# A graph network layer: deeper row and sum buffers, another order of the first loads, and factors in PSUM

**Profile.** How to read it: one execution, slowest core, us unless ns; L and a number is a source line. 1 busy time by engine, 2 the same in 40 slices (tenths; PEclk the granted TensorE clock), 3 DMA queues, 4 the chain that set the end, 5 groups by cost and what they waited for, 6 DMA issues and landing times. The chain is left out here.

```text
span 1540.5 us, 30184 instructions
## 1 busy us (share of the span) xinstructions
PE 1058.1 (69%) x6217; PEld 799.6 (52%) x6217; DVE 1098.2 (71%) x3621; ACT 719.2 (47%) x1524; POOL 1147.0 (74%) x1190
## 2 busy tenths in 40 slices
PE   0114666788878877777787788727877777777772
PEld 0103545667666666666676666524545444445541
DVE  7776666788787777868677777737777776666662
ACT  2003444566555555655555555414454544444441
POOL 7777777567777777777777777757777777777776
PEclk9999999999999999999999999858999998888886
DMA  7995454333333333333333333221111111111110
GB/s 166 368 343 157 139 157 146 95 97 104 99 101 99 95 95 94 104 90 100 93 97 99 91 97 93 75 50 42 40 39 37 38 40 34 38 38 35 38 27 20
DMA packets 130382, 146.67 MB, mean 95 GB/s; under 512 B 77396, under 2 KB 80097, under 8 KB 130118
## 3 DMA queue, kind: packets, MB, share of 16 engines
q1 hardware_dynamic: 78128, 77.98, 17.0%
q0 software_dynamic: 37632, 41.31, 12.3%
q10 hardware_dynamic: 14486, 25.90, 4.4%
HBM read 65.11 MB, written 80.48 MB: 95 GB/s over the span
## 5 line engine op out<-in xcount | busy, mean ns | idle before, releaser
L458 POOL DMA_INDIRECT prop_sums<-sm,sum_at x196 | 191.8, 979 | 71.1 <-issue 57.0
L454 POOL DMA_INDIRECT xg<-in_x_dram,src_at x196 | 187.7, 958 | 74.2 <-issue 57.3
L454 POOL DMA_INDIRECT y_all<-in_x_dram,dst_i x196 | 189.0, 965 | 59.6 <-issue 59.6
L454 POOL DMA_INDIRECT xg<-edge_rows,edge_at x196 | 185.0, 944 | 59.9 <-issue 59.3
L578 PE MATMUL p_t<-x1t,wt 128*128 128x512 f32 x196 | 110.0, 643 | 99.8 <-ACT x1t L771 99.8
L762 ACT ACTIVATE sqd<-p_e 128x512 f32<-128x512 f32 x98 | 58.5, 597 | 152.4 <-PE p_e L544 105.3
L669 PE MATMUL p_w<-xt,wt 128*128 128x512 f32 x98 | 64.8, 748 | 92.1 <-ACT xt L900 92.1
L462 POOL DMA_INDIRECT out_dram<-sm,out_at x100 | 100.5, 1005 | 30.4 <-issue 29.5
L454 POOL DMA_INDIRECT xg<-prop_sums,dst_at x100 | 96.9, 969 | 32.1 <-issue 31.8
L462 POOL DMA_INDIRECT out_dram<-vd,out_at x96 | 96.2, 1002 | 29.2 <-issue 28.9
L544 PEld LDWEIGHTS p_e<-z_w,xdt 128*128 128x128 f32 x784 | 114.6, 210 | 4.6
(11 more groups left out here) (240 smaller groups left out, 3092.3 us busy)
## 6 DMA issues: line engine op xcount, KB each, us to landing
prop_sums<-y_all SPq DMA_DIRECT2D x49, 512.0 KB, 6.0
xd<-in_x_dram SPq DMA_DIRECT2D x98, 256.0 KB
out_dram<-od ACTq DMA_DIRECT2D x98, 256.0 KB
edge_rows<-y_all SPq DMA_DIRECT2D x14, 686.0 KB, 4.5
prop_sorted<-sm SPq DMA_DIRECT2D x49, 128.0 KB, 2.0
xd<-prop_sorted SPq DMA_DIRECT2D x25, 128.0 KB, 2.2
y_all<-in_x_dram,dst_i POOLq DMA_INDIRECT x196, 4.4
xg<-in_x_dram,src_at POOLq DMA_INDIRECT x196
```

The lines of the kernel that those rows point to most:

```text
L454: nc.gpsimd.indirect_dma_start(to, None, table, bass.IndirectOffsetOnAxis(ap=index, axis=0))\
L458: nc.gpsimd.indirect_dma_start(table, bass.IndirectOffsetOnAxis(ap=index, axis=0), of, None)\
```

**Starting point.**

| | before |
|---|---|
| median time of 3 runs | 1544.2 us |
| the profiled execution's time / its span | 1542.6 / 1540.5 us |
| GpSimd busy | 1147.0 us, 74%, 1190 instructions |
| VectorE / TensorE / ScalarE busy | 1098.2 / 1058.1 / 719.2 us |
| scatters of sums L458, x196 | 191.8 us busy, 979 ns each, 57.0 us between them ("issue") |
| gathers of source features into xg L454, x196 | 187.7 us busy, 958 ns each, 57.3 us "issue" |
| gathers of edge records into xg L454, x196 | 185.0 us busy, 944 ns each, 59.3 us "issue" |
| gathers before the first phase L454, x196 | 189.0 us busy, 965 ns each, 59.6 us "issue" |

**Reference program.**

```python
x = layernorm(x + L0(x, [src, dst], edge_weight, edge_weight_n2))
x = layernorm(x + L1(x, [src, dst], edge_attr_32))
# L0: Wh = h @ W + b; sim = cosine(Wh[row], Wh[col]); base = adj * softplus(c0 * deg + c1) * (row != col)
#     scale * (c[0] * segsum(base * relu(sim) * Wh[col], row)
#              - c[1] * segsum(base * relu(-sim) * Wh[col], row) + c[2] * Wh)
# L1: h = silu([x[row], x[col], e] @ We1.T + be1); m = silu(h @ We2.T + be2); agg = segsum(m, row)
#     silu([x, agg] @ Wn1.T + bn1) @ Wn2.T + bn2
```

**Modification.** The first phase has three `xg` buffers and four `sm` buffers. GpSimd gathers two groups ahead, and scatters group i-6 behind the gathers of group i. The target numbers `dst_i` are loaded ahead of the source numbers, and the three fills of memory with zeros go from GpSimd to ScalarE. In the second phase the last step of the reciprocal root is written by two instructions, the first into the PSUM bank `p_d`; the transposed edge features go into the bank `p_e` instead, which the node network's hidden layer uses too, so that two waits are added. The second phase's four gather buffers are the three `xg` and one `zd`, and its four result buffers the four `sm`.

```diff
-        xg = [sb(f"xg{q}", [P, G, ROW + F]) for q in range(2)]
+        xg = [sb(f"xg{q}", [P, G, ROW + F]) for q in range(3)]
-        sm = [sb(f"sm{q}", [P, G, F]) for q in range(2)]
+        sm = [sb(f"sm{q}", [P, G, F]) for q in range(4)]
-        pg = [xg[0][:, :, 0:F], xg[1][:, :, 0:F]] + [a[:, 0:G * F].rearrange("p (g f) -> p g f", g=G) for a in zd]
-        res = [a[:, :, :] for a in sm] + [a[:, P:P + G * F].rearrange("p (g f) -> p g f", g=G) for a in vd]
+        pg = [a[:, :, 0:F] for a in xg] + [zd[0][:, 0:G * F].rearrange("p (g f) -> p g f", g=G)]
+        res = [a[:, :, :] for a in sm]
+        p_ef = p_e[:, 0:P]
@@ SyncE @@
+            sp.wait_ge(dst_pad, 1)
+            load_edges(sp, dst_i, dst, dst_in)
             sp.wait_ge(src_pad, 1)
             load_edges(sp, src_i, src, src_in)
             sp.wait_ge(pads_set, 1)
-            load_edges(sp, dst_i, dst, dst_in)
@@ GpSimd @@
+            nc.gpsimd.memset(dst_i[96:P, :], 0).then_inc(dst_pad, 1)
...
-            ch.step(nc.gpsimd.memset(dst_i[96:P, :], 0))
...
-            nc.gpsimd.memset(stage, 0.0).then_inc(zero_set, 1)
-            pool.wait_ge(zero_set, 1)
-            nc.gpsimd.memset(ef_st[96:P, REST * EF:T * EF], 0.0).then_inc(zero_set, 1)
-            pool.wait_ge(zero_set, 2)
-            nc.gpsimd.memset(zero, 0.0).then_inc(zero_set, 1)
...
-            for i in range(GROUPS + 4):
-                q = i % 2
+            for i in range(GROUPS + 6):
+                q = i % 3
                 if i < GROUPS:
-                    wait(pool, a_xt_ps, i - 1)
-                    wait(pool, a_edge, i - 1)
-                    for n in range(i, i + 2 if i == 0 else i if i == 1 else i + 1):
+                    wait(pool, a_xt_ps, i - 2)
+                    wait(pool, a_edge, i - 2)
+                    for n in range(i, i + 3 if i == 0 else i if i < 3 else i + 1):
                         for j, t in enumerate(tiles(n)):
-                            gather(xg[n % 2][:, j, ROW:ROW + F], x, src_at[:, t:t + 1], a_xg[n % 2])
+                            gather(xg[n % 3][:, j, ROW:ROW + F], x, src_at[:, t:t + 1], a_xg[n % 3])
...
-                if i == 2:
+                if i == 5:
                     pool.wait_ge(sums_zero, 16 * GROUPS)
                     pool.wait_ge(flags_set, 1)
-                if i >= 4:
-                    wait(pool, a_sum, i - 4 + 1)
-                    for j, t in enumerate(tiles(i - 4)):
-                        scatter(sums_all, sum_at[:, t:t + 1], sm[q][:, j, :], a_acc[q])
+                n = i - 6
+                if n >= 0:
+                    wait(pool, a_sum, n + 1)
+                    for j, t in enumerate(tiles(n)):
+                        scatter(sums_all, sum_at[:, t:t + 1], sm[n % 4][:, j, :], a_acc[n % 4])
@@ TensorE, second phase @@
                 if live(i - 3):
                     wait(pe, b_agg, i - 3 + 1)
                     wait(pe, b_n, i - 3)
+                    wait(pe, b_eft, least(i - 1, GROUPS))
                     mm(p_e[:, :], wt[:, 6, :], xt[1 - q][:, :], start=True, stop=True).then_inc(b_n_ps, 1)
...
-                    tr(p_d[:, 0:P], efg, ident[:, :]).then_inc(b_ef_ps, 1)
+                    wait(pe, b_n, least(i - 3 + 1, GROUPS))
+                    tr(p_ef, efg, ident[:, :]).then_inc(b_ef_ps, 1)
@@ ScalarE, first of all @@
+            act.wait_ge(zero_col_set, 1)
+            nc.scalar.copy(ef_st[96:P, REST * EF:T * EF],
+                           zero_col[96:P, :].to_broadcast([P - 96, (T - REST) * EF])).then_inc(zero_set, 1)
+            nc.scalar.copy(stage, zero_col[:, :].unsqueeze(2).to_broadcast([P, 9, 2 * F])).then_inc(zero_set, 1)
+            nc.scalar.copy(zero, zero_col[:, :].to_broadcast([P, ZW])).then_inc(zero_set, 1)
@@ VectorE @@
-                    wait(dve, a_acc[q], (h - 1) * (16 * G))
-                    wait(dve, a_lin[q], (h - 1) * 16)
-                    TT(sm[q][:, :, :], p_s[:, G * F:2 * G * F].rearrange("p (g f) -> p g f", f=F),
+                    wait(dve, a_acc[(r + 2) % 4], (i - 2) // 4 * (16 * G))
+                    wait(dve, a_lin[(r + 2) % 4], (i - 2) // 4 * 16)
+                    TT(sm[(r + 2) % 4][:, :, :], p_s[:, G * F:2 * G * F].rearrange("p (g f) -> p g f", f=F),
...
-                    for n in range(4, ROOT_STEPS):
+                    for n in range(4, ROOT_STEPS - 1):
                         rsqrt_step(ch, n, NE, ry)
+                    ch.need(ch.root)
+                    for to, cols in ((p_d, slice(0, 2 * G)), (ry, slice(2 * G, NE))):
+                        ch.root = ch.mark(STT(to[:, cols], rw[:, cols], 0.5632793307304382, ry[:, cols], ALU.add,
+                                              ALU.mult))
                     ch.need(ch.root)
...
-                    TT(halves(x1e), halves(wh[:, :, :]), bc(ry[:, 0:2 * G], F), ALU.mult).then_inc(b_x1, 1)
+                    TT(halves(x1e), halves(wh[:, :, :]), bc(p_d[:, 0:2 * G], F), ALU.mult).then_inc(b_x1, 1)
```

More of the change, by code:

```diff
@@ L40 @@
 LAG, B_LAG = 5, 9
-B_STEPS = 36
+B_STEPS = 40
 def over_groups(eng, groups, body, chain=None, per_pass=0, step=2, lag=LAG):
@@ L162, in gnn @@
         warm = sb("warm", [1, 1])
+        zero_col = sb("zero_col", [P, 1])
         cs = sb("cs", [P, 3])
@@ L242, in gnn @@
         sqo = sqv[:, 0:G * F]
-        pg = [xg[0][:, :, 0:F], xg[1][:, :, 0:F]] + [a[:, 0:G * F].rearrange("p (g f) -> p g f", g=G) for a in zd]
-        res = [a[:, :, :] for a in sm] + [a[:, P:P + G * F].rearrange("p (g f) -> p g f", g=G) for a in vd]
+        pg = [a[:, :, 0:F] for a in xg] + [zd[0][:, 0:G * F].rearrange("p (g f) -> p g f", g=G)]
+        res = [a[:, :, :] for a in sm]
         p_t, p_x, p_w, p_z, p_s, p_d, p_e, p_o = (ps(n) for n in
                                                   ("p_t", "p_x", "p_w", "p_z", "p_s", "p_d", "p_e", "p_o"))
-        src_pad = sem("src_pad"); pads_set = sem("pads_set"); zero_set = sem("zero_set"); consts_set = sem("consts_set")
+        p_ef = p_e[:, 0:P]
+        src_pad = sem("src_pad"); dst_pad = sem("dst_pad"); zero_col_set = sem("zero_col_set"); pads_set = sem("pads_set"); zero_set = sem("zero_set"); consts_set = sem("consts_set")
         src_in = sem("src_in"); edges_in = sem("edges_in"); params_in = sem("params_in")
@@ L265, in gnn @@
         od_set = sem("od_set"); od_out = sem("od_out")
-        a_edge = sem("a_edge"); a_xg = [sem("a_xg0"), sem("a_xg1")]
+        a_edge = sem("a_edge"); a_xg = [sem(f"a_xg{k}") for k in range(3)]
         a_xt_ps = sem("a_xt_ps"); a_xt = sem("a_xt"); a_wh_ps = sem("a_wh_ps"); a_wh = sem("a_wh")
@@ L271, in gnn @@
         a_run = sem("a_run"); a_sum_ps = sem("a_sum_ps"); a_sum = sem("a_sum")
-        a_acc = [sem("a_acc0"), sem("a_acc1")]; a_lin = [sem("a_lin0"), sem("a_lin1")]; a_chain = sem("a_chain")
+        a_acc = [sem(f"a_acc{k}") for k in range(4)]; a_lin = [sem(f"a_lin{k}") for k in range(4)]; a_chain = sem("a_chain")
         b_pl = [sem("b_pl0"), sem("b_pl1")]; b_pg = [sem(f"b_pg{k}") for k in range(4)]
@@ L412, in body_a @@
                     sp.dma_start(prop[bass.ds((i - 3) * (G * P), G * P), :].rearrange("(g p) f -> p g f", p=P),
-                                 sm[1 - q][:, :, :]).then_inc(a_lin[1 - q], 16)
+                                 sm[(r + 1) % 4][:, :, :]).then_inc(a_lin[(r + 1) % 4], 16)
                 if len(steps) > 1:
@@ L425, in _ @@
             straight(GROUPS, body_a, 4)
-            sp.wait_ge(a_lin[0], 16 * ((GROUPS + 1) // 2))
-            sp.wait_ge(a_lin[1], 16 * (GROUPS // 2))
+            for k in range(4):
+                sp.wait_ge(a_lin[k], 16 * len(range(k, GROUPS, 4)))
             sp.wait_ge(xdt_set, CHUNKS)
@@ L435, in _ @@
             ch = Chain(pool, pool_chain)
+            nc.gpsimd.memset(dst_i[96:P, :], 0).then_inc(dst_pad, 1)
+            pool.wait_ge(dst_pad, 1)
             nc.gpsimd.iota(edge_no[:, :], pattern=[[1, T]], base=0, channel_multiplier=T)
@@ L489, in _ @@
                         gather(xg[q][:, j, 0:ROW], meta, edge_at[:, t:t + 1], a_xg[q])
-                if i == 2:
+                if i == 5:
                     pool.wait_ge(sums_zero, 16 * GROUPS)
                     pool.wait_ge(flags_set, 1)
-                if i >= 4:
-                    wait(pool, a_sum, i - 4 + 1)
-                    for j, t in enumerate(tiles(i - 4)):
-                        scatter(sums_all, sum_at[:, t:t + 1], sm[q][:, j, :], a_acc[q])
+                n = i - 6
[3 more added lines that the diff above has]
+                        scatter(sums_all, sum_at[:, t:t + 1], sm[n % 4][:, j, :], a_acc[n % 4])
             pool.wait_ge(a_edge, GROUPS)
-            pool.wait_ge(a_acc[0], 16 * G * ((GROUPS + 1) // 2))
-            pool.wait_ge(a_acc[1], 16 * G * (GROUPS // 2))
+            for k in range(4):
+                pool.wait_ge(a_acc[k], 16 * G * len(range(k, GROUPS, 4)))
             pool.wait_ge(x1d_set, CHUNKS)
@@ L598, in body_a @@
                 if live(i):
-                    wait(pe, a_xg[q], (h + 1) * (32 * G))
```

(12 more changed lines are left out.)

**Outcome.** Run time went down by 1.6%.

The changed kernel takes 1518.03 us (median of three runs, 1517.56 to 1519.53), against 1544.2 us. The ratio is 0.9841, with a 95% interval of 0.9828 to 0.9855: 1.6% faster. By the ratio this is 24.5 us of 1544.2; the two medians lie 26.2 us apart and the spans of the two profiled executions 24.4.

A forecast was written before the change was run, and what follows sets the result against it. GpSimd's queue was taken to bound the kernel nearly everywhere. Drain 12 us, start waits 4 and compute starting sooner 2 sum to 18 us: 1544 less 18 is 1526 us, 8 times in 10 between 1513 and 1541.

The forecast's parts named there:

- What bounds the kernel: GpSimd's queue nearly everywhere: 1176 indirect transfers, about 1,490 of 1,540 us; only shortening its waits moves the end.
- The two depths: First phase: 4 us gained from waits at its start with three row buffers, 12 us at its end.
- The waits at the start: First phase's start: about 15 us of waits against some 19, compute still setting the pace; 4 us gained.
- The drain: First phase's end: last gather goes out some 10 us sooner, before six groups of scatters; sums' waits nearly vanish; 12 us.
- the room that the forecast claimed: First phase: TensorE starved 42.6 us on gathered rows between 350 and 1000 us, so compute can follow a saturated GpSimd.
- The earlier start: Kernel's head: first gather about 3.5 us sooner without three memsets, not worth 3.5 us at the end.
- compute starting sooner: At the sort: VectorE no longer runs beside memsets, sources load about 1 us later; 1 to 2 us sooner, 2 summed.
- The second phase: GpSimd saturated from 1027.93 us to the end; extra VectorE instruction and factors in PSUM move nothing if groups stay under 10.3 us.
- The slower rival: Second phase: shared PSUM bank makes a group 10.9 us, not 10.3; 49 groups cost 30 us, 1556 us; slower chance 0.06.

**Why the prediction was right, and where its steps missed.**

**What bounds the kernel.** The forecast was that GpSimd's queue of 1176 indirect transfers bounds nearly everything, and that only its waits can be won. Right, and this is the main cause of the 1.6%: the waits of GpSimd in the first phase. Its waits for row buffers and for sums went from 15.4 and 14.1 us to 10.0 and 0.9 us, the first phase from 771.2 to 752.4 us, 18.8 of the 24.4 us that the span lost. With both depths (three row buffers instead of two, and scatters six groups behind the gathers instead of four) undone the kernel took 1538.0 us against 1518.0, with the old waits back (15.3 and 15.1 us); beside the kernel before on the same chip that is a ratio of 0.9947, and 0.9841 with both depths, 16 us. TensorE's granted clock is no rival: it was 0.918 in the profiled execution before and 0.929 after, and nine executions of the kernel before at clocks from 0.915 to 0.936 lay within 3.4 us of each other.

**The two depths.** The forecast summed them as two separate gains, 4 us from the third row buffer at the start and 12 us from the longer distance of the scatters at the end. Their sum of 16 us is what the runs give, but the split was wrong, because they don't add, and that the sum came out is luck. With three row buffers and the scatters four groups behind the kernel took 1539.0 us, a ratio of 0.996; with two row buffers and the scatters six groups behind 1534.2 us, 0.9946. Beside the 0.9947 of neither, each alone is worth nothing, and both give 0.9841. The queue is served in order: with rows deep alone, GpSimd runs on to the first scatter and stands there 13.8 us; with scatters far alone, it stands at the rows for 12.4, 3.0 and 6.0 us. The traces part the two places. The waits at the end follow the distance of the scatters: 9.9 us in two waits at four groups, 4.4 at five, none at six, with two row buffers or three. The waits up to 360 us need both: 18.4 us before, 18.9 with rows deep alone, 22.7 with scatters far alone, 8.5 with both. Five groups behind instead of six took 1522.4 us, a ratio of 0.9868 (9.3 us of waits at the start): the distance has to cover the time until the first sums are there, at about 318 us, and the sixth group took away the 4.4 us at the end.

**The waits at the start.** The forecast took 4 us off some 19, since compute would set the pace for the next groups, and kept about 15. This term was mis-sized: they fell by 9.9 us, from 18.4 to 8.5. The first wait alone fell from 12.1 to 3.2 us, as the forecast's own eight more transfers, 10 us of the queue's time (an estimate, 8 times the 1.25 us from one to the next), fit into it, and the next ones were 3.0, 0.9 and 1.3 us: the time did not come back there.

**The drain.** The forecast gave 12 us for the last gather's going out before more scatters. Right in its mechanism: that gather went out at 967.4 us, before 28 scatters that follow without a wait (seven groups, where the forecast counted six; five before, where it counted four), and the waits for sums vanished. The term was too large: the two waits that were there to win at the end were 6.0 and 3.7 us, 9.6 together. TensorE had the room that the forecast claimed: its starving on gathered rows between 350 us and the end of the gathers fell from 42.6 to 23.3 us.

**The earlier start.** The forecast said that 3.5 us at the head of the queue are not worth 3.5 us at its end, since the first phase waits for compute. Right: with loads and fills put back the kernel took 1519.9 us, with a ratio of 0.9836 not to be told from 0.9841, and the second phase began 0.8 us later. The 2 us given to compute starting sooner are not shown at the end; compute's arrival at the first group scatters over 5 us in kernels whose start is the same. One part of the step does show: the VectorE pass that took 2.40 us beside a memset of 2.44 us on GpSimd takes 0.26 us without it, and 2.40 us again when the fills are put back. These are the memset before and the pass after:

```profile
4.25 2.44 POOL L449 MEMSET y_all<- 32x2816 f32 x1
...
4.86 0.26 DVE L940 TENSOR_SCALAR y_all<-y_all 128x196 f32<-128x196 f32 x1
```

**The second phase.** The forecast said that it moves by nothing, as GpSimd is full there and the factors in PSUM are VectorE's affair. This step failed. GpSimd is full, but its transfers are not all equally long: of those that began while VectorE multiplied two SBUF operands most took longer, up to 1.46 us instead of 0.94. With that factor in PSUM the phase went from 512.6 to 510.1 us, and with it alone put back into SBUF it took 515.6 us, all 5.5 us of it in the transfers; the kernel took 1523.1 us, a ratio of 0.9861 whose interval still meets that of 0.9841. The Trainium skill has a rule for this in "SBUF — State Buffer", section "Who interferes with whom": VectorE and GpSimd share a pair of ports, and an instruction of VectorE with two SBUF inputs contends with a GpSimd instruction that reads SBUF. The trace agrees for indirect transfers, 1.22 us against 0.94. Where the same section tells of a probe in which a `tensor_tensor` of VectorE did not stall a DMA, these transfers differ, and the measurement decides. Which part of the transfer's issue is held, such as its read of the indices from SBUF, is not shown. The slower rival that I had named, the shared PSUM bank lifting a group over GpSimd's 10.3 us, did not come: GpSimd waited for nothing over 0.3 us in the second phase.

The prediction of 1526 us lies 8 us above the 1518 measured: 2.5 us are the second phase, 3.9 are what came ahead of it (21.9 us of the span where 18 were forecast: mostly some 6 us more gone from the waits at the start and over 2 less from those at the end), and 1.8 are the difference between the medians, 26.2 us apart, and the two profiled spans, 24.4 us apart.

**What to carry to other kernels.**

Where one in-order queue bounds a kernel, add up its waits by releaser: that is what a change of buffers can win, and no more. Deepen what stands ahead and what stands behind in that queue together, since one alone only moves the wait to the other. And when an engine is full, look at how long its single instructions take beside what runs elsewhere: an operand moved to PSUM on VectorE, for one more small instruction, made GpSimd's transfers shorter (384.7 us for 392 of them, against 390.2).

**What was not expected of the hardware.**

An indirect transfer's issue on GpSimd lengthened from 0.94 us to as much as 1.46 us when it began during a VectorE product of two SBUF operands of 512 columns (38 of 58 such transfers took 1.05 us or more), and none of 149 took over 1.02 us during the same product with its factor in PSUM. The hold goes the other way too: the VectorE pass of 128x196 elements took 2.40 us beside the GpSimd memset, and 0.26 us without it. The Trainium skill, in "SBUF — State Buffer", section "Who interferes with whom", calls the shared pair an exclusive lock held for the whole instruction; the 2.40 us beside a memset of 2.44 us agree with that.
